# Tanh kept in its PSUM bank, minima of q and k moved to ScalarE, new instruction orders in a vision-tower kernel

## The diff under test

ScalarE writes tanh back into the PSUM bank that it reads, and VectorE multiplies from there; the four SBUF buffers are gone. The waits of all products that share a bank with a gate product name the multiply instead of the tanh where it is the last reader. min(exp(x), 1) becomes exp(-relu(-x)), both passes on ScalarE; for k the relu is taken per image and the exponential once for both. The sum of two biases moves from VectorE's set-up to TensorE and one small copy. The banks are dealt out anew, and all orders (TensorE, ScalarE, VectorE, GpSimd, the DMA queue) are new lists.

```diff
-        th = [sb(f"th{k}", [P, N]) for k in range(4)]
...
-        W2_B = ((6, 7), (0, 1), (5, 4), (7, 3))
-        W2L_B = 4
-        W3_B = 1
+        W2_B = ((3, 0), (6, 1), (6, 3), (2, 0))
+        W2L_B = 2
...
             def gate_tanh(s, u):
                 m = u // 2
                 act.wait_ge(s_done, 10 * (s - 1) + (10 if u == UNITS - 1 else u + 1))
-                if UNITS * (s - 1) + u - 3 > 0:
-                    act.wait_ge(gated_set, UNITS * (s - 1) + u - 3)
-                act.activation(th[(u + s) % 4][:, :], bank(W2L_B if u == UNITS - 1 else W2_B[m][u % 2]), ACT.Tanh, bias=b2_half[:, m:m + 1],
-                               scale=0.5).then_inc(th_set, 1)
+                th = bank(W2L_B if u == UNITS - 1 else W2_B[m][u % 2])
+                act.activation(th, th, ACT.Tanh, bias=b2_half[:, m:m + 1], scale=0.5).then_inc(th_set, 1)
...
             def gate_pixels(s, u):
...
-                dve.scalar_tensor_tensor(by_tile(gated[u % 4][:, :]), by_tile(th[(u + s) % 4][:, :]), 1.0,
-                                         x_view(s, u), ALU.add, ALU.mult).then_inc(gated_set, 1)
+                th = bank(W2L_B if u == UNITS - 1 else W2_B[u // 2][u % 2])
+                dve.scalar_tensor_tensor(by_tile(gated[u % 4][:, :]), by_tile(th), 1.0, x_view(s, u), ALU.add,
+                                         ALU.mult).then_inc(gated_set, 1)
...
-                act.activation(eq[:, 0:n], bank(Q_B, n), ACT.Exp).then_inc(eq_set, 1)
+                act.activation(eq[:, 0:n], bank(Q_B, n), ACT.Relu, scale=-1.0).then_inc(nq_set, 1)
...
+                act.activation(eq[:, 0:n], eq[:, 0:n], ACT.Exp, scale=-1.0).then_inc(eq_set, 1)
...
-                act.activation(ek[0:tw, img, 0:nt, :], src[:, :, 0:C], ACT.Exp).then_inc(ek_set, 1)
+                act.activation(ek[0:tw, img, 0:nt, :], src[:, :, 0:C], ACT.Relu, scale=-1.0).then_inc(nk_set, 1)
...
+                act.activation(ek[0:tw, :, 0:nt, :], ek[0:tw, :, 0:nt, :], ACT.Exp, scale=-1.0).then_inc(ek_set, 1)
...
-                dve.tensor_scalar(eq[:, 0:n], eq[:, 0:n], 1.0, None, ALU.min).then_inc(eq1_set, 1)
...
-                dve.tensor_scalar(ek[0:tw, :, 0:nt, :], ek[0:tw, :, 0:nt, :], 1.0, None, ALU.min).then_inc(ek1_set, 1)
...
             for step in range(16, 52):
-                expert_h1(step - 11, 1); w3(step - 1, 0); w3(step - 1, 1); expert_h2(step - 11, 0)
-                expert_h2(step - 11, 1); channels_u(step - 2); expert_h1(step - 11, 2); kv_prod(step - 2)
-                w3(step - 1, 2); expert_out(step - 11, 0); q_prod(step - 2); w2(step - 1, 4)
-                expert_h2(step - 11, 2); expert_out(step - 11, 1); w1(step, 0); w1(step, 1); w3(step - 1, 3)
-                w1(step, 2); w1(step, 3); kv_outer(step - 2); expert_out(step - 11, 2); gates_channels(step - 10)
-                expert_bias(step - 11); w3(step - 1, 4); attention(step - 8); expert_h1(step - 10, 0)
-                center_a(step - 1); w1(step, 4); out_tokens(step - 11); channels_y(step - 9); att_channels(step - 8)
-                tokens_a(step - 1); router(step - 9); w2(step, 0); out_proj(step - 8); w2(step, 1); logits(step - 9)
-                w2(step, 2); w2(step, 3)
+                att_channels(step - 9); router(step - 10); w2(step - 1, 0); logits(step - 10)
+                expert_h1(step - 11, 1); out_proj(step - 9); expert_h2(step - 11, 0); expert_h2(step - 11, 1)
+                expert_h1(step - 11, 2); w2(step - 1, 1); expert_out(step - 11, 0); expert_h2(step - 11, 2)
+                expert_h1(step - 10, 0); w2(step - 1, 2); w3(step - 1, 0); w3(step - 1, 1); w1(step, 0); w1(step, 1)
+                w3(step - 1, 2); gates_channels(step - 10); channels_u(step - 2); w2(step - 1, 3); kv_prod(step - 2)
+                expert_out(step - 11, 1); w1(step, 2); w1(step, 3); q_prod(step - 2); w2(step - 1, 4)
+                expert_out(step - 11, 2); w3(step - 1, 3); kv_outer(step - 2); expert_bias(step - 11)
+                w3(step - 1, 4); attention(step - 8); center_a(step - 1); w1(step, 4); channels_y(step - 9)
+                out_tokens(step - 11); tokens_a(step - 1)
```

More of the change, by code:

```diff
@@ L162, in build @@
         ps = ctx.enter_context(nc.psum_tensor("ps", [P, 8, 512], F32))
-        W1_B = 7
-        W2_B = ((6, 7), (0, 1), (5, 4), (7, 3))
-        W2L_B = 4
+        W1_B = 5
+        W2_B = ((3, 0), (6, 1), (6, 3), (2, 0))
+        W2L_B = 2
         W3_B = 1
[L171 to L179, removed]
-        Y_B = 6
[L181 to L188, removed]
+        CTR_B = 7
+        XT_B = 4
+        U_B = 6
+        Q_B = 0
+        KV_B = (6, 3)
+        KVO_B = 3
+        ATT_B = (3, 0)
+        ATC_B = 7
+        WO_B = (5, 6)
+        Y_B = 6
+        RT_B = 5
+        LOGIT = (5, 6)
+        GT_B = 7
+        H1_B = ((5, 7), (7, 1), (3, 0))
+        H2_B = ((2, 4), (5, 7), (2, 0))
+        EO_B = 4
+        OUT_B = 1
         pack_loaded = [sem(f"pack_loaded{k}") for k in range(3)]
@@ L345, in _ @@
-            store_out(51); save_gates(53); store_out(52); spread_gates(53); save_gates(54); store_out(53)
-            spread_gates(54); save_gates(55); spread_gates(55); store_out(54); save_gates(56); spread_gates(56)
-            store_out(55); save_gates(57); spread_gates(57); store_out(56); store_out(57)
+                load_x(step - 2); save_gates(step - 12); spread_gates(step - 12); store_out(step - 13)
+            load_x(50); save_gates(40); spread_gates(40); load_x(51); store_out(39); save_gates(41)
@@ L363, in w1 @@
                         pass
-                    else:
-                        pe.wait_ge(v_set, 2 * (s - 2) + 2)
-                        pe.wait_ge(kf_set, 2 * (s - 2) + 2)
+                    elif 2 <= s <= 9:
+                        pe.wait_ge(h1_set, s - 1)
+                    elif s == 10:
+                        pe.wait_ge(h2_set, s - 9)
+                    else:
+                        pe.wait_ge(f1_set, E * (s - 11) + 2)
                 if m < 4:
@@ L409, in w2 @@
                     elif 2 <= s <= 8:
-                        pe.wait_ge(kvsum_set, s - 1)
-                        pe.wait_ge(th_set, UNITS * (s - 1))
-                    elif 9 <= s <= 11 or 52 <= s <= 53 or s == 55:
+                        pe.wait_ge(v_set, 2 * (s - 2) + 2)
+                        pe.wait_ge(kf_set, 2 * (s - 2) + 2)
+                        pe.wait_ge(h_set, s - 1)
+                    elif 9 <= s <= 10:
                         pe.wait_ge(h2_set, s - 8)
-                        pe.wait_ge(kvsum_set, s - 1)
+                        pe.wait_ge(h_set, s - 1)
+                    elif s == 11 or s == 13:
+                        pe.wait_ge(gate_step, GATE_STEPS * (s - 10) + 1)
+                        pe.wait_ge(f1_set, E * (s - 11) + 4)
@@ L415, in w2 @@
                     else:
                         pe.wait_ge(h2_set, s - 8)
-                        pe.wait_ge(outt_set, s - 11)
+                        pe.wait_ge(f1_set, E * (s - 11) + 4)
+                if m == 2:
+                    if s <= 10:
+                        pe.wait_ge(gated_set, UNITS * (s - 1) + 2)
+                        pe.wait_ge(gated_set, UNITS * (s - 1) + 4)
+                    else:
+                        pe.wait_ge(gated_set, UNITS * (s - 1) + 4)
+                        pe.wait_ge(f1_set, E * (s - 10))
@@ L491, in center_a @@
                     pass
+                elif 1 <= r <= 8:
+                    pe.wait_ge(xca_set, r)
+                elif r == 9:
+                    pe.wait_ge(attc_set, r - 8)
                 else:
-                    pe.wait_ge(h_set, r)
+                    pe.wait_ge(gatesc_set, r - 9)
                 for img in range(2):
@@ L551, in kv_outer @@
                 pe.wait_ge(kf_set, 2 * r + 2)
-                if 50 <= r <= 51 or r == 55:
-                    pe.wait_ge(outt_set, r - 9)
+                if r == 7 or r == 10:
+                    pe.wait_ge(kf_set, 2 * r + 2)
+                    pe.wait_ge(nk_set, 2 * r + 2)
+                elif r == 11 or r == 13 or r == 51:
+                    pe.wait_ge(att_set, 2 * (r - 6))
+                    pe.wait_ge(clsatt_set, (r - 7) // CHUNKS + 1)
                 else:
@@ L569, in attention @@
                 pe.wait_ge(kvm_set, i + 1)
[L570 to L575, removed]
-                else:
-                    pe.wait_ge(gh_set, E * (t - 3))
+                if t == 5 or t == 7 or t == 45:
+                    pe.wait_ge(v_set, 2 * (t + 6) + 2)
+                    pe.wait_ge(kf_set, 2 * (t + 6) + 2)
+                    pe.wait_ge(qf_set, t + 7)
+                    pe.wait_ge(nq_set, t + 7)
+                elif t >= 51:
+                    pe.wait_ge(gh_set, E * (t - 3))
+                    pe.wait_ge(f1_set, E * (t - 3))
+                else:
+                    pe.wait_ge(qf_set, t + 7)
+                    pe.wait_ge(nq_set, t + 7)
+                    pe.wait_ge(kvsum_set, t + 7)
                 if (t - 1) % CHUNKS == 0:
@@ L593, in att_channels @@
```

(168 more changed lines are left out.)

1233 lines of the change are left out of this document (543 added, 690 removed).

## What the kernel has to compute

```python
t = unfold3x3(x)                                  # 9 shifted copies of each pixel's channels
h1 = relu(t @ W1 + b1)
s = sigmoid(h1 @ W2 + b2)                         # 576 gates per pixel
h = (t * s) @ W3 + b3
...
q, k = elu(q) + 1.0, elu(k) + 1.0                 # on the layer-normed, rms-normed tokens
kv = einsum('bnhd,bnhm->bhdm', k, v)
z = 1.0 / (einsum('bnhd,bhd->bnh', q, k.sum(axis=1)) + 1e-6)
att = einsum('bnhd,bhdm,bnh->bnhm', q, kv, z) @ w_out + b_out
...
logits = softmax(relu(f @ router_w1 + router_b1) @ router_w2 + router_b2)
top_w, top_i = top_k(logits, 2)                   # three-layer experts, weighted by softmax(top_w)
```

## The kernel as it stood

| | before |
|---|---|
| device time, median of 3 | 1742.86 us |
| the profiled execution's own time | 1740.92 us |
| its span | 1739.1 us |
| TensorE busy (matmul) | 1580.8 us, 91% |
| VectorE busy | 1383.0 us, 80% |
| ScalarE busy | 928.9 us, 53% |
| GpSimd busy | 798.4 us, 46% |
| mean granted TensorE clock | 0.983 |

### One profiled run, no edit

The page is one execution under the profiler, slowest core; times in us unless marked ns, Lnnn a source line. Parts: engine busy times, 40 slices in busy tenths (PEclk is TensorE's granted clock), DMA queues, the critical chain, the costliest instruction groups (busy, mean ns, idle before and its releaser), DMA issues. The chain is left out here.

```text
span 1739.1 us, 37700 instructions
## 1 busy us (share of the span) xinstructions
PE 1580.8 (91%) x12477; PEld 731.3 (42%) x12477; DVE 1383.0 (80%) x3577; ACT 928.9 (53%) x1928; POOL 798.4 (46%) x574
## 2 busy tenths in 40 slices
PE   7999999999999999999999999999999999978767
PEld 2334443444444444444444444444444444433332
DVE  3546778788889888888888888898888888876775
ACT  4555555555555555555555555555555555543332
POOL 0224636454545454545454545454545464554531
PEclk9999999999999999999999999999999999988888
DMA  3222243333333333333333333343333343333333
GB/s 132 81 79 68 63 117 85 95 107 94 108 94 108 94 108 95 107 94 109 92 110 93 110 92 111 90 112 91 112 92 110 109 94 102 72 76 76 76 75 82
DMA packets 77181, 165.81 MB, mean 95 GB/s; under 512 B 6048, under 2 KB 62272, under 8 KB 76992
## 3 DMA queue, kind: packets, MB, share of 16 engines
q1 hardware_dynamic: 76992, 163.42, 35.4%
HBM read 149.34 MB, written 14.05 MB: 94 GB/s over the span
## 5 line engine op out<-in xcount | busy, mean ns | idle before, releaser
L1395 DVE SCALAR_TENSOR_TENSOR gated<-th,x_tile 128x448 f32<-128x448 f32 x504 | 362.0, 747 | 14.9 <-ACT th L1011 10.3
L1011 ACT ACTIVATE th<-ps,b_half 128x448 f32<-128x448 f32 x504 | 297.2, 639 | 108.1 <-DVE gated L1395 44.7
L1143 ACT ACTIVATE f<-ps,packed 128x448 f32<-128x448 f32 (+1 forms) x342 | 197.2, 624 | 119.3 <-PE ps L791 106.0
L463 PE MATMUL ps<-gated,w_half 128*64 128x448 f32 x896 | 212.0, 557 | 51.4 <-DVE gated L1395 51.2
L1268 POOL TENSOR_TENSOR rstd_u<-var_u,exponent 112x8 f32<-112x8 f32 (+1 forms) x57 | 95.2, 1670 | 333.8 <-DVE var_u L1418 333.4
L1732 DVE SCALAR_TENSOR_TENSOR gh<-ps,eb_neg,gate_sp 128x448 f32<-128x448 f32 (+1 forms) x342 | 220.9, 668 | 17.1 <-PE ps L822 12.5
L442 PE MATMUL ps<-h,packed 64*128 64x448 f32 x896 | 207.7, 565 | 2.6 <-DVE g_logit L1649 1.4
L369 PE MATMUL ps<-x_tile,packed 128*64 128x448 f32 x896 | 191.3, 548 | 12.1 <-DMA x_tile<-x_rows 7.1
L846 PE MATMUL ps<-gh,packed 128*64 128x448 f32 (+1 forms) x684 | 165.2, 562 | 22.3 <-DVE gh L1732 21.4
L791 PE MATMUL ps<-y,packed 64*128 64x448 f32 (+1 forms) x684 | 171.9, 577 | 9.8 <-DVE res L1743 3.3
L1268 POOL TENSOR_TENSOR rms_b<-ms_b,exponent 112x8 f32<-112x8 f32 (+1 forms) x57 | 96.7, 1696 | 182.7 <-DVE ms_b L1570 182.5
(11 more groups left out here) (140 smaller groups left out, 3046.5 us busy)
## 6 DMA issues: line engine op xcount, KB each, us to landing
gate_sp<-gates_d SPq DMA_DIRECT2D x112, 672.0 KB, 8.4
x_tile<-x_rows SPq DMA_DIRECT2D x56, 672.0 KB, 7.2
x_tile<-x_rows SPq DMA_DIRECT2D x56, 560.0 KB, 5.2
out<-out_t SPq DMA_DIRECT2D x56, 224.0 KB, 5.0
gates_d<-gates_c SPq DMA_DIRECT2D x112, 10.5 KB
packed<-pack SPq DMA_DIRECT2D x1, 748.0 KB, 9.4
packed<-pack SPq DMA_DIRECT2D x1, 448.0 KB, 6.0
packed<-pack SPq DMA_DIRECT2D x1, 365.0 KB, 3.1
```

Source lines behind the costliest of these rows:

```text
L463: pe.matmul(bank(W3_B, p0=64 * img, p1=64 * img + 64), w3_half[:, m * C:(m + 1) * C], gated[u % 4][:, :], start=(m == 0), stop=False).then ...
L1011: act.activation(th[(u + s) % 4][:, :], bank(W2L_B if u == UNITS - 1 else W2_B[m][u % 2]), ACT.Tanh, bias=b2_half[:, m:m + 1], scale=0.5). ...
L1143: act.activation(f1[j % 4][:, 0:n], bank(H1_B[j // 2][j % 2], n), ACT.Relu, bias=cst("eb1")[:, j // 2:j // 2 + 1]).then_inc(f1_set, 1)
L1395: dve.scalar_tensor_tensor(by_tile(gated[u % 4][:, :]), by_tile(th[(u + s) % 4][:, :]), 1.0, x_view(s, u), ALU.add, ALU.mult).then_inc(gat ...
```

## On the chip

Faster: a run takes 3.8% less time than it did.

The kernel after takes 1677.57 us (median of 4 runs, 1674.61 to 1680.87) against 1742.38 us before (4 runs beside it): ratio 0.9622, 95% interval 0.959 to 0.9654. That is 65 us less, where 48 us were forecast.

The account below looks back on a forecast made before the run. TensorE was taken to bound the kernel; about 46 us of its waits for VectorE and a few us in the tail gave 1743 - 48 = 1695 us, 8 times in 10 between 1652 and 1745.

Parts of the forecast that it names:

- its waits for two products of VectorE: TensorE's waits for the gated product, 51.2 us, and the finished gates, 25.1 us, were claimed as the time to win.
- 60% of the 76 us: Of TensorE's waits that VectorE ends, 76 us in all, this share was claimed to come back, about 46 us.
- the multiply would come down from 789 to 677 ns: VectorE's gate multiply, reading tanh from PSUM, would match the expert multiply; nine per step would give back 1.0 us.
- the minima, 0.9 us of VectorE per step: Taking the two minima, 17.4 and 14.1 us per 1000 us, from VectorE would save about 0.9 us per step.
- a bank held until the multiply: Strongest opposing case: old waits stay, PSUM banks freed later add about 0.7 us to each of about 50 steps: 1778 us.
- A few us more in the tail: Beyond the 46 us, a few us would come back in the tail, where TensorE is busy only 73 of 100 us.

## Review

### Why the prediction was right, and where it was off

The main cause of the 65 us: the gate multiply no longer reads two SBUF operands while GpSimd works, in an order of work that can use this. "The minima" below are min(exp(x), 1) for q and k, "the old arithmetic" is tanh in SBUF with the minima on VectorE. In the new orders, with the minima on VectorE in both, taking tanh out of SBUF brought the kernel from 1724.6 to 1678.6 us, 46 us; with the minima on ScalarE in both, from 1704.6 to 1677.6 us, 27 us. With GpSimd's large operations cut to 8 columns the same step brought 1.4 us, so it is GpSimd that made tanh in SBUF slow. The orders alone, with the old arithmetic, brought 18 us. That sum hides two sides: alone they made the steady part (block 16 to 50) 43.0 us shorter, of 62.1 us for the whole change, and the warm-up and the part behind block 50 24.6 us longer. Tanh in PSUM, with the minima still on VectorE, then took 18.9 us from the steady part and 25.1 us from the other two.

- That TensorE bounds the kernel and that its waits for two products of VectorE (the gated product and the finished gates), 76 us in all, are what can be had: right. Both went (to under 0.9 and to 2.5 us), the steady step fell from 28.99 to 27.11 us, and TensorE is now busy 499.29 of 500 us there.
- That 60% of the 76 us, 46 us, would come back: the mis-sized term. The share had no row behind it. The steady part alone gave 62 us (986.27 to 924.18 us between the starts of blocks 16 and 50). A floor was at hand: TensorE was busy 917.1 of the 986.3 us before, so 69 us were to be had, and after the change only 1.1 us of 924.2 are left without a matmul.
- That the multiply would come down from 789 to 677 ns, since the expert multiply, which reads PSUM, takes 677: the right direction for a wrong reason, so luck. A multiply from SBUF had a median of 618 ns before, with some of 1.45 us during GpSimd's operations; from PSUM all take 611 to 627 ns. The mean of a group hid two populations, and nine multiplies per step gave back 1.5 us (789 to 620 ns), not 1.0. The Trainium skill, GPSIMD Engine Reference, section Specifications, says that GpSimd shares its SBUF interfaces with VectorE, with contention for VectorE's instructions with two SBUF inputs or in a two-port mode; the trace agrees, 1.45 us against 0.62.
- That the minima, 0.9 us of VectorE per step, would help: not in this kernel. With the minima back on VectorE and tanh in PSUM it took 1678.6 us against 1677.6. Their worth depends on what else holds VectorE: in the old orders with nothing else changed they brought 22 us (1742.7 to 1720.9), and in the new orders with tanh in SBUF 20 us (1724.6 to 1704.6). The savings of the minima and of tanh are not to be added: each ends at the same limit, a full TensorE.
- That a bank held until the multiply would open new waits, 35 us in the worst case: it opened 4.4 us, the wait of gate products for multiplies, and 0.9 us in the product for q.
- A few us more in the tail: 3.2 us behind block 50, and 1.0 in the warm-up. Both stages are hardly better than before; but they would have been worse, by 11.3 and 13.3 us, with the new orders and the old arithmetic. With tanh alone put back into SBUF, 23.1 of the 30.2 us between the two profiled spans lie in these two stages. So that is where most of the 27 us of tanh in PSUM lies.

What stays open: tanh in PSUM in the old orders. By the lists of instructions it can't run there with the old banks: a product of the experts takes over a bank whose multiply stands, on VectorE, behind work on k that waits for a later product on TensorE. It needs other orders or banks. So the orders' share is known only without tanh in PSUM (18 us), not with it. Also open is why tanh in SBUF costs most outside the steady part: that GpSimd's large operations are needed for it is shown, since with them cut the two stages differ by 0.7 and 2.5 us, but which instructions carry the loss there is not.

### What to carry to other kernels

Look at the least, median and greatest duration of a VectorE group before its mean is used as a cost: here a spread from 0.61 to 1.51 us at one shape came from GpSimd running at the same time, and moving one of two SBUF operands into PSUM took it away without shortening the work. When one engine bounds the steady state, the floor of the step is that engine's own work (917 of 986 us here), and several savings that feed it are not additive. Dating the blocks by one instruction per step splits a result into warm-up, steady part and tail, which the total hides: here the orders alone won 43 us in one and lost 25 in the others.

### What the runs showed of the hardware

- An instruction of VectorE with two SBUF operands that starts while one of GpSimd's operations over 512 columns runs is held until shortly before that ends, and then takes its usual time, however small it is. Before the change, one over 48 elements took 1.27 us in place of 0.20 while GpSimd's sum of 512 columns ran until 1029.91. GpSimd and VectorE in the timeline of before:

```profile
1028.30 1.61 POOL L1332 TENSOR_TENSOR w_b<-v_b,xt_ring 112x512 f32<-112x512 f32 x1
```

```profile
1028.71 1.27 DVE L1698 TENSOR_TENSOR g_e<-g_rest,gs_top 112x48 f32<-112x48 f32 x1
```

- With one SBUF operand it depends on the instruction. With both arithmetic changes taken back, the minimum of k (512 columns) took 418 ns at best and 1267 at the median, since in the new orders it falls into a GpSimd operation. A reciprocal or a reduction was not held; before the change a reduction at 1002.71 us took its usual 0.19 us in the middle of one, and this reciprocal its 0.20 us:

```profile
1026.95 1.27 POOL L1324 TENSOR_TENSOR v_b<-g_b,h 112x512 f32<-112x512 f32 x1 [1.68 <-DVE g_b L1579]
1027.02 0.20 DVE L1689 RECIPROCAL gs_inv<-gs_tot 112x8 f32<-112x8 f32 x1
```

- Nor does every GpSimd operation hold: its power over 8 columns took 1.64 us from 1023.63 us on, and a multiply of two SBUF operands inside it, at 1024.17 us, took its usual 0.61 us.
- GpSimd is held as well, when VectorE started first: its sum for w_b took a mean of 1588 ns before and 1276 after (500 to 1450 us). The one shown above, at 1028.30 us, took 1.61 us; this multiply from SBUF was running when it started:

```profile
1028.17 0.61 DVE L1395 SCALAR_TENSOR_TENSOR gated<-th,x_tile 128x448 f32<-128x448 f32 x1
```

- ScalarE's tanh over its own bank took 607 ns, into SBUF 631 to 635. The Trainium skill, ScalarE: Activation LUTs, section Step-by-step: what each stage is for, calls PSUM the faster destination for ScalarE; the trace agrees, by 4 to 5%.
